# Expert numbers in fours, joined halves of stack and wi, and more neighbours taken by shifting DMAs

**Profiler page.** The page is one execution under the profiler, slowest core; times in us unless marked ns, Lnnn a source line. Parts: engine busy times, 40 slices in busy tenths (PEclk is TensorE's granted clock), DMA queues, the critical chain, the costliest instruction groups (busy, mean ns, idle before and its releaser), DMA issues. The chain is left out here.

```text
span 77.8 us, 2104 instructions
## 1 busy us (share of the span) xinstructions
PE 72.1 (93%) x638; PEld 68.1 (88%) x638; DVE 48.4 (62%) x141; ACT 37.0 (48%) x74; POOL 15.9 (20%) x33
## 2 busy tenths in 40 slices
PE   5988989999999999999969999999699999999960
PEld 6944678999999999999959999999679999999950
DVE  0019593960150798829751976497869975779680
ACT  0643385650275458338533763393456454564400
POOL 5507642600062034007000610080000000000000
PEclk9999999999999999999999999999999999999999
DMA  0998949898988998997899799869998701010312
GB/s 19 314 303 244 354 163 375 274 322 316 293 299 256 294 342 269 293 326 258 286 289 344 263 327 281 318 214 292 287 327 244 255 20 56 0 67 8 101 34 67
DMA packets 10475, 18.27 MB, mean 235 GB/s; under 512 B 1506, under 2 KB 2786, under 8 KB 10466
## 3 DMA queue, kind: packets, MB, share of 16 engines
q1 hardware_dynamic: 9072, 15.08, 57.1%
q0 software_dynamic: 960, 2.62, 12.0%
q10 hardware_dynamic: 434, 0.44, 2.1%
HBM read 6.08 MB, written 2.10 MB: 105 GB/s over the span
## 5 line engine op out<-in xcount | busy, mean ns | idle before, releaser
L598 PE MATMUL bank<-xT,w_slot 128*128 128x128 f32 x256 | 33.9, 277 | 1.6 <-issue 1.2
L605 PE MATMUL bank<-w,hT 128*128 x256 | 33.5, 276 | 0.1
L598 PEld LDWEIGHTS bank<-xT,w_slot 128*128 128x128 f32 x256 | 31.3, 192 | 2.4 <-issue 2.1
L605 PEld LDWEIGHTS bank<-w,hT 128*128 128x128 f32 x256 | 30.9, 192 | 0.4 <-issue 0.4
L341 ACT ACTIVATE hT<-bank 128x512 f32<-128x512 f32 x32 | 19.0, 595 | 22.3 <-PE bank L598 22.2
L419 DVE TENSOR_TENSOR y<-bank,x_sb 128x512 f32<-128x512 f32 (+2 forms) x13 | 6.3, 484 | 10.5 <-PE bank L605 10.5
L439 DVE TENSOR_TENSOR point<-q,y 128x512 f32<-128x512 f32 (+2 forms) x12 | 6.0, 501 | 7.2 <-ACT q L328 7.2
L447 DVE SCALAR_TENSOR_TENSOR local<-side,z_sb,point 128x128 f32<-128x128 f32 x31 | 9.2, 346 | 1.1
L275 POOL DMA_DIRECT2D near<-y x5 | 3.1, 621 | 28.2 <-DVE y L419 28.2
L328 ACT ACTIVATE q<-y,lin_far,neg_zr 128x128 f32<-128x128 f32 x20 | 8.7, 483 | 0.0
L328 ACT ACTIVATE q<-y,lin,neg_zr 128x128 f32<-128x128 f32 x11 | 5.4, 490 | 6.9 <-DVE y L419 6.9
(11 more groups left out here) (41 smaller groups left out, 34.9 us busy)
## 6 DMA issues: line engine op xcount, KB each, us to landing
w_slot<-w SPq DMA_DIRECT2D x28, 256.0 KB, 4.0
near<-y POOLq DMA_DIRECT2D x10, 252.0 KB, 4.6
xT<-in_xt SPq DMA_DIRECT2D x8, 256.0 KB, 4.5
x_sb<-in_xs SPq DMA_DIRECT2D x8, 256.0 KB, 4.4
out<-res SPq DMA_DIRECT2D x5, 256.0 KB, 4.4
a_sb<-in_a SPq DMA_DIRECT2D x2, 256.0 KB, 4.6
out<-res SPq DMA_DIRECT2D x4, 128.0 KB, 1.9
b_sb<-in_b SPq DMA_DIRECT2D x1, 256.0 KB, 3.0
```

The lines of the kernel that those rows point to most:

```text
L598: last = nc.tensor.matmul(h_bank[b % 2][:, c * S:(c + 1) * S], w1_slot[:, b % NS, c * P:(c + 1) * P], xT[:, b], start=True, stop=True)
L605: last = nc.tensor.matmul(acc, hT[:, b % NH, c], w2[:, bass.ds(e, 1), c * D:(c + 1) * D].rearrange("p a d -> p (a d)"), start=(c == 0), st ...
```

**Old kernel.**

| what | value |
|---|---|
| median of 3 runs | 79.8 us (78.97 to 79.85) |
| profiled execution | 79.68 us, its span 77.8 us |
| TensorE busy, products | 72.1 us (93%) |
| TensorE busy, weight loads | 68.1 us (88%) |
| VectorE busy | 48.4 us (62%) |
| ScalarE busy | 37.0 us (48%) |
| GpSimd busy | 15.9 us (20%) |
| granted TensorE clock | 1.00 over the whole span |

**Computes.**

```
h = relu(x @ wi.T + 2 * (x @ common_a.T) @ common_b.T + 2 * (x @ expert_a[e].T) @ expert_b[e].T)
y = x + h @ wo.T + (the same two low-rank parts of wo)
lap_x = y[d-1] - 2 y + y[d+1]       # along d, borders reflected
lap_y = y[s-1] - 2 y + y[s+1]       # along s, borders reflected
out = y + zX * lap_x + zY * lap_y + zR * y * (1 - y)
```

**Change tried.** The stack of factors for experts 0 to 3 and wi come in two transfers of joined halves (`bw`). Expert 6 gets wi by a sum of VectorE instead of a product with half the identity. The numbers of the experts are read by a helper, several at once, without bounds checks. The pairs of rows 20 to 25 take neighbours along s by shifting DMAs; y has four buffers instead of three. The order of VectorE's work, of the loads' queues and of GpSimd's work is changed with it, and ScalarE's queue issues the last store.

```diff
 BEGIN = [max(rows.stop + 1, LEAD + 2) for rows in UNITS]
 NO = 3
 NB = 3
+YB = 4
 NR = 4
 
 
 
+
 LAP_AT = {2: 2, 1: 1}
-SHIFTED = [u for u in range(NU) if SIZE[u] == GROUP]
-
-TWO_NUMBERS_AT = 23
+LAP_FROM = 16
+SHIFTED = [u for u in range(NU) if UNITS[u].start < 26]
 
 Q_AHEAD = {4: {}, 2: {0: (0,)}, 1: {0: (0,)}}
 Q_BEHIND = {4: {0: (0, 1, 2), 1: (3,)}, 2: {0: (1,)}, 1: {}}
 
 
 
-W1_ADDS, W1_SUMS = 8, 4
+W1_ADDS, W1_SUMS = 9, 4
 W2_ADDED = (0, 1, 2, 4, 5, 6)
 W2_SCALED = (3, 7)
 
-def build(nc, itok, z, a1, b1, a2, b2, wiT, woT, xs, xt, out):
+def numbers(nc, itok_sb, engine, first, end):
+
+    _, values = nc.values_load_multi_w_load_instructions(
+        itok_sb[0:1, first:end], engines=[engine], min_val=0, max_val=E - 1, bass_reorder=False,
+        skip_runtime_bounds_check_because="an expert's number by the kind of the input: 0 to E - 1")
+    return dict(zip(range(first, end), values))
+
+
+def build(nc, itok, z, a1, bw, b1, a2, b2, woT, xs, xt, out):
...
         a1_sb = sb("a1_sb", [P, Q, D])
-        b1_sb = sb("b1_sb", [P, Q, F])
+
+        bw_sb = sb("bw_sb", [P, 2, 2, F // 2])
+        b1_sb = sb("b1_sb", [P, F])
         a2_sb = sb("a2_sb", [P, Q, F])
         b2_sb = sb("b2_sb", [P, Q, D])
-        wi_sb = sb("wi_sb", [P, F])
...
-        y = sb("y", [P, NB, GROUP, D])
+        y = sb("y", [P, YB, GROUP, D])
...
+        def wi_of(columns):
+            return bw_sb[:, 0 if columns == LEFT else 1, 1]
...
         def _(sp):
-            sp.dma_start(b1_sb[:, 0], b1[0]).then_inc(ld_b1[0], 16)
-            sp.dma_start(wi_sb[:], wiT).then_inc(ld_wi, 16)
+            for half in range(2):
+                sp.dma_start(bw_sb[:, half].rearrange("p n f -> p (n f)"), bw[half]).then_inc(ld_bw[half], 16)
+            sp.dma_start(a2_sb[:, 0], a2[0]).then_inc(ld_a2[0], 16)
+            sp.wait_ge(ld_bw[0], 16)
             sp.dma_start(xT[:, 0:GROUP].rearrange("d j s -> d (j s)"), xt[0]).then_inc(ld_xT[0], 16)
-            sp.wait_ge(ld_b1[0], 16)
-            sp.dma_start(a2_sb[:, 0], a2[0]).then_inc(ld_a2[0], 16)
-            sp.dma_start(b2_sb[:].rearrange("p q d -> p (q d)"), b2).then_inc(ld_b2, 16)
             sp.dma_start(wo_sb[:], woT).then_inc(ld_wo, 16)
             sp.dma_start(a2_sb[:, 1], a2[1]).then_inc(ld_a2[1], 16)
...
             load_xT(1)
             sp.wait_ge(ld_itok, 16)
-            first_experts = [expert_of(b) for b in range(BY_DMA, NS)]
+            experts = numbers(nc, itok_sb, mybir.EngineType.SP, BY_DMA, B)
             sp.wait_ge(w1_added, W1_ADDS)
             sp.wait_ge(w1_finished, W1_SUMS)
-            sp.wait_ge(w1_copied, 1)
-            for b, e in zip(range(BY_DMA, NS), first_experts):
-                slot_by_dma(b, e)
+            for b in range(BY_DMA, NS):
+                slot_by_dma(b, experts[b])
...
-            for u in range((B - 20) // GROUP + 1, NU):
+            for u in range((B - 20) // GROUP + 1, NU - 1):
...
+            nc.gpsimd.dma_start(itok_sb[:], itok).then_inc(ld_itok, 16)
+            nc.gpsimd.dma_start(z_sb[:].rearrange("p n b -> p (n b)"), z.to_broadcast([P, 3 * B])).then_inc(ld_z, 16)
+            for half in range(2):
+                pool.wait_ge(ld_bw[half], 16)
+            for n, (m, columns) in enumerate([(3, LEFT), (3, RIGHT), (7, LEFT), (7, RIGHT)]):
+                pool.wait_ge(w1_scaled, n + 1)
+                nc.gpsimd.tensor_tensor(w1[:, m, columns], w1[:, m, columns], wi_of(columns),
+                                        ALU.add).then_inc(w1_finished, 1)
+            pool.wait_ge(ld_wo, 16)
+            for n, m in enumerate(W2_SCALED):
+                pool.wait_ge(w2_scaled, n + 1)
+                nc.gpsimd.tensor_tensor(w2[:, m], w2[:, m], wo_sb[:], ALU.add).then_inc(w2_finished, 1)
+
...
             for u in SHIFTED:
-                k, rows = u % 2, y[:, u % NB].rearrange("p j d -> p (j d)")
-                both = near[:, k].rearrange("p n j d -> p n (j d)")
+                n = SIZE[u]
+                k, rows = u % 2, y[:, u % YB, 0:n].rearrange("p j d -> p (j d)")
+                both = near[:, k, :, 0:n].rearrange("p n j d -> p n (j d)")
                 pool.wait_ge(y_done, u + 1)
                 if u >= 2:
                     pool.wait_ge(far_done, u - 1)
 
                 nc.gpsimd.dma_start(both[0:P:P - 1], rows[1:P - 1:P - 3].unsqueeze(1).to_broadcast(
-                    [2, 2, GROUP * D])).then_inc(near_in[k], 16)
+                    [2, 2, n * D])).then_inc(near_in[k], 16)
                 nc.gpsimd.dma_start(both[1:P - 1, 0], rows[0:P - 2]).then_inc(near_in[k], 16)
                 nc.gpsimd.dma_start(both[1:P - 1, 1], rows[2:P]).then_inc(near_in[k], 16)
...
             act.dma_start(a1_sb[:].rearrange("p q d -> p (q d)"), a1).then_inc(ld_a1, 16)
-            act.dma_start(b1_sb[:, 1], b1[1]).then_inc(ld_b1[1], 16)
-            act.dma_start(itok_sb[:], itok).then_inc(ld_itok, 16)
-            act.dma_start(z_sb[:].rearrange("p n b -> p (n b)"), z.to_broadcast([P, 3 * B])).then_inc(ld_z, 16)
+            act.dma_start(b1_sb[:], b1).then_inc(ld_b1, 16)
+            act.dma_start(b2_sb[:].rearrange("p q d -> p (q d)"), b2).then_inc(ld_b2, 16)
             nc.scalar.activation(act_warm[:], zeros[:, 0:1], ACT.Copy)
-
...
             scale_w1(3, RIGHT, 8, w1_scaled)
             act.wait_ge(ld_itok, 16)
-            first_experts = [expert_of(1), expert_of(2)]
-            scale_w1(7, LEFT, 10, w1_scaled)
-            scale_w1(7, RIGHT, 10, w1_scaled)
-            scale_w1(6, WHOLE, 12, w1_copied)
+            experts = numbers(nc, itok_sb, mybir.EngineType.Activation, 1, 3)
+            scale_w1(7, LEFT, 9, w1_scaled)
+            scale_w1(7, RIGHT, 9, w1_scaled)
             scale_w2(0, 4, bank[3])
             act.wait_ge(w1_added, W1_ADDS)
             act.wait_ge(w1_finished, W1_SUMS)
-            act.wait_ge(w1_copied, 1)
-            fill_slot(1, first_experts[0])
-            fill_slot(2, first_experts[1])
+            fill_slot(1, experts[1])
+            fill_slot(2, experts[2])
...
+            act.wait_ge(res_done, NU)
+            act.dma_start(out[:, UNITS[LAST]], res[:, LAST % NR, 0:SIZE[LAST]]).then_inc(stored[LAST % NR], 16)
...
+            def fill_slot(b, e, columns):
+                nc.vector.tensor_copy(w1_slot[:, b, columns], w1[:, bass.ds(e, 1), columns].rearrange(
+                    "p a f -> p (a f)")).then_inc(slot_dve, 1)
+
+            def add_half_w1(m, columns, m1_count):
                 dve.wait_ge(m1_ready, m1_count)
                 nc.vector.scalar_tensor_tensor(out=w1[:, m, columns], in0=m1_bank(m, columns)[:, columns],
-                                               scalar=ALPHA, in1=wi_sb[:, columns], op0=ALU.mult,
+                                               scalar=ALPHA, in1=wi_of(columns), op0=ALU.mult,
                                                op1=ALU.add).then_inc(w1_added, 1)
 
-            dve.wait_ge(ld_wi, 16)
+            def add_w1(m, m1_count):
+                dve.wait_ge(m1_ready, m1_count)
+                nc.vector.scalar_tensor_tensor(out=w1[:, m].rearrange("p (n f) -> p n f", n=2),
+                                               in0=bank[m][:, :].rearrange("p (n f) -> p n f", n=2),
+                                               scalar=ALPHA, in1=bw_sb[:, :, 1], op0=ALU.mult,
+                                               op1=ALU.add).then_inc(w1_added, 1)
+
+            dve.wait_ge(ld_bw[0], 16)
             for m in range(3):
-                add_w1(m, LEFT, m + 1)
+                add_half_w1(m, LEFT, m + 1)
+            dve.wait_ge(ld_bw[1], 16)
             for m in range(3):
-                add_w1(m, RIGHT, J + m + 1)
+                add_half_w1(m, RIGHT, J + m + 1)
             dve.wait_ge(ld_itok, 16)
-            first_experts = [expert_of(0), expert_of(3)]
-            add_w1(4, WHOLE, 9)
-            add_w1(5, WHOLE, 11)
+            experts = numbers(nc, itok_sb, mybir.EngineType.DVE, 0, BY_DMA)
+            add_w1(4, 10)
+            add_w1(6, 11)
+            add_w1(5, 12)
             dve.wait_ge(w1_added, W1_ADDS)
             dve.wait_ge(w1_finished, W1_SUMS)
-            dve.wait_ge(w1_copied, 1)
-            fill_slot(0, first_experts[0])
+            fill_slot(0, experts[0], LEFT)
+            fill_slot(0, experts[0], RIGHT)
...
             def add_near(u):
                 dve.wait_ge(near_in[u % 2], 48 * (u // 2 + 1))
-                nc.vector.tensor_tensor(far[:, u % 2], near[:, u % 2, 0], near[:, u % 2, 1],
+                n = SIZE[u]
+                nc.vector.tensor_tensor(far[:, u % 2, 0:n], near[:, u % 2, 0, 0:n], near[:, u % 2, 1, 0:n],
                                         ALU.add).then_inc(far_done, 1)
 
...
-            for u in range(5):
+            for u in range(4):
                 add_x(u)
                 neighbours(u)
                 if u > 0:
...
                     finish(u - 1)
                 points(u)
                 local_terms(u)
+                if u == 1:
```

(118 more changed lines are left out.)

34 lines of the change are left out of this document (2 added, 32 removed).

**Forecast.** TensorE, busy for whole stretches, was taken to set the order. Gains of 0.7 (first row), 1.35 (three products), 0.4 (stops) and 0.1 (last store), less 0.5 (tail), sum to 2.05 us: 79.8 becomes 77.8 us, range 76.5 to 79.2.

**Effect.**

| | before | changed |
|---|---|---|
| median of 4 runs each | 79.54 us (78.97 to 79.85) | 75.72 us (75.51 to 76.2) |
| profiled execution, its span | 79.68 us, 77.8 us | 76.2 us, 74.0 us |
| instructions in the span | 2104 | 1918 |

The granted clock is 1.00 in both profiled executions.

The account below looks back on a forecast made before the run.

Parts of the forecast that it names:

- fewer instructions for the expert numbers may spare part of one: In TensorE's stream: two stops with "issue" as releaser cost about 2 us; sparing part of one gains 0.4 us on average.
- The start: Ahead of the first hidden row: VectorE's sums start earlier with wi joined, half_eye product and copy go; 0.7 us gain.
- The three tridiagonal products that left TensorE: In TensorE's stream: Laplace products for rows 20 to 25 leave, 0.43 to 0.51 us each, together 1.35 us gain.
- The tail: Behind row 29: VectorE gets 1.0 us more work for rows 24 and 25; 0.5 us charged as loss.
- The last store: At the kernel's end: issuing the last store from ScalarE's queue saves perhaps 0.1 us.
- The way to the other side: Rows 24 and 25: shifting transfers land late, four numbers at a time stall TensorE; 80.2 us; chance of slower 0.04.

**Why the prediction was wrong.**

The forecast was 77.8 us, 2 us less, from a starting time of 79.8 us; measured were 75.72 us beside 79.54 us.

**The main cause of the outcome.** The change took two kinds of wait out of TensorE's stream, worth about 2.0 us together, and three products, worth 1.37 us. The waits are those for the reads of the expert numbers one by one and those for VectorE's order at row 20. With only the reads in fours, the kernel before took 78.62 us instead of 79.45; with only VectorE's order changed at row 20, 78.52 us instead of 79.42; with both 77.43 us instead of 79.42. The changed kernel with single reads put back took 77.63 us instead of 75.72.

**The step that failed: "fewer instructions for the expert numbers may spare part of one: 0.4 us on average".** The prediction saw two stops in TensorE's stream, in front of rows 16 and 24, where the profile names only "issue" as what ended the idle time, and it priced them at about 2 us. It then took only a fifth of that, because it left their cause at that word. The measured term is 1.86 us of the span (2.24 us lost before, 0.38 us after); reads and VectorE's order both have a part in it. With 1.86 in place of 0.4 the prediction's own sum gives 76.3 us, outside its range of 76.5 to 79.2 us. A likely cause was to be seen in the kernel before alone: the reads of expert numbers into registers stand on TensorE's queue, are not counted as busy, and one of 1687 ns ended 0.4 us ahead of the set that came late; at the other stop two reads stood in a row, because the program asks for two numbers there. The word "instructions" was wrong too: the kernel before with single reads but without the instructions of the bounds checks took 79.27 us beside 79.45, ratio 1.0003 (0.994 to 1.0065). The reads count, not what stands behind each.

**The order of VectorE, left out of the sum.** The prediction spoke of it only in the tail. In the middle the sum with x for rows 20 and 21 moved ahead of four local terms (1.14 us), and that is worth 0.9 us on the kernel before and 1.2 us on top of the reads in fours. The chain goes over three engines: VectorE makes y late, ScalarE, which makes the factor of the point term from y, waits 2.34 us at row 20 and so gives the relu of row 23 late, TensorE waits for the relu. With the order changed ScalarE's wait is 1.09 us. ScalarE looked harmless with half of its time free.

**The start: booked 0.7 us, measured 0.28.** The prediction took VectorE's start at 5.51 us for a wait on wi alone, though the row that it cites names TensorE's merge products as what ended the wait. wi did land then (issued at 1.19, 4.3 us to landing), but with wi in the joined transfer VectorE started at 5.50 all the same, while the first products began at 4.16 and ScalarE, which waits for the fourth of them, at 5.54. That the products' ends are the second limit is argued from these starts; no run isolated it. The gain that came is that of the dropped product and copy, less the added sum: the copy into the first slot starts at 9.56 us instead of 9.71, and the first row needs only half of it. The size is uncertain: between executions with the same start code the first hidden row moved by up to 0.64 us.

**The three tridiagonal products that left TensorE: right.** 1.35 us were booked, 1.37 us stand in the timeline before. With these rows given back to TensorE in the changed kernel, the three take 1.30 us in its timeline; its time of 77.58 us, 1.86 more, agrees only loosely, with a ratio to before of 0.9486 to 1.0048.

**The tail: charged 0.5 us, measured nothing.** The charge was for VectorE's extra sums behind row 29. VectorE still waited 0.19 us for TensorE before its last sum with x, and with the extra sums taken out again the stretch from the last row's first product for its neighbours to the end was 3.43 us against 3.42. VectorE did run late there, but only by 0.14 us: its sum with x for row 30 started 1.23 us after the last output products began, where it was 1.09 us before. The local terms of row 29, moved behind that sum, made the room; that is read from the order, no run isolated it. The 0.5 us charged for nothing and the 0.42 us too much at the start nearly cancel, which is luck.

**The last store: booked 0.1, measured 0.19 us**, from VectorE's last instruction to the span's end.

**The way to the other side**, a slower kernel, had late shifting transfers and stalls from four numbers at a time. The transfers for pairs landed 3.3 us after issue, where the prediction feared the 4.6 us of the larger ones, and VectorE waited for none of them. The eight reads of four took 512 ns in the median, where the 32 reads of one before took 356 ns; one of the eight stands in front of a stop of 0.31 us.

**What to carry to other kernels.**

A gap in front of an engine with "issue" as releaser is to be followed into the engine's queue before it is priced: look at what stands there that isn't counted as busy, register reads above all, and at its longest duration rather than its median. Read such numbers several at once: here four took 512 ns in the median and one took 356 ns. A stop's place in one trace proves little where the long read falls elsewhere in the next; put the suspect back alone and take the time. When one engine works in order for two consumers, trace each late hand-over back through every engine: an engine with half its time free can still pass a late y on to the bottleneck.

**What the runs showed of the hardware.**

- A register read of a number in SBUF on TensorE's queue took 296 to 1687 ns in one execution; the longest in three executions began at 38.2, 52.7 and 45.1 us, so its place is not fixed. The one of 1687 ns stood before a set that came 0.79 us late. In the four profiled executions with 32 single reads the longest were 1687, 1188, 1065 and 1436 ns.
- A read of four numbers took 330 ns at the least and 1230 ns at the most in four executions of kernels with reads in fours, so it has long ones too; there are only 8 of them instead of 32. In one of these executions a read of 1053 ns made no set late. One read of 28 numbers on SyncE's queue took 1853 ns, so the price is not flat: about 66 ns for each of the 28.
- Single reads instead of fours cost 0.8 us in the kernel before and 1.9 us in the changed one. In the latter's profile the median read was longer too (505 ns against 356 ns). Whether its additional transfers of shifted neighbours lengthen the reads was not tried, and stays open.
